# Cross-attention and feed-forward layer: key turns moved into the score stage, a small load split in quarters, and a new order of loads on one DMA queue

## The edit

Three things are changed. The four key units of the second sequence leave the head loop: one runs after `scores(0)`, three after `scores(1)`, each in a PSUM bank of its own, and one of them is copied out by VectorE instead of ScalarE; the first sequence's units go to heads 13, 14, 15 and behind the loop. The high and low parts of the small query weights (`qr_b`) are made in quarters instead of halves. And SyncE issues the loads in another order: `w_o` and `w_uv` ahead of the second spread, and two feed-forward loads ahead of each of the last three spreads. `values(0)` also moves behind `scores(3)`, and VectorE's steps follow that.

```diff
-UNIT_HEADS = (9, 10, 11, 12, 13, 14, 15, H)
+UNIT_HEADS = (13, 14, 15, H)
+QR_PARTS = 4
+QR_HIGHS = (1, 3, 7, 10)
+QR_LOWS = (2, 4, 8, 11)
+FFN_BETWEEN = {1: (0, 1), 2: (2, 3), 3: (4, 5)}
...
 # SyncE
-                for s in range(STEPS):
-                    hs = slice(wo_heads(s)[0], wo_heads(s)[-1] + 1)
-                    sp.dma_start(wo[:, hs, :], a["wo"][:, hs, :]).then_inc(wo_in[s], 16)
-                    spread(s)
+                for s in range(2):
+                    load_out_heads(s)
+                spread(0)
+                sp.wait_ge(win_in[1], 16)
+                for s in range(2, STEPS):
+                    load_out_heads(s)
                 load(uv[:, :, :], "uv", uv_in)
-                load(down_s[:, :], "down_s", ds_in)
-
+                spread(1)
                 sp.wait_ge(l_mm, H)
                 sp.wait_ge(r_mm, H // 2)
                 sp.wait_ge(edge_ok, 1)
                 for s in range(SEQS):
                     sp.wait_ge(tab_out[s], 16)
                     sp.wait_ge(mean_ok, s + 1)
-                for c in range(IC):
-                    if c == IC - 5:
-
-                        sp.wait_ge(key_mm, SEQS * UNITS)
-                        for s in range(STEPS):
-                            sp.wait_ge(gath[s], gathered(s))
+                for s in range(1, STEPS):
+                    if s > 1:
+                        spread(s)
+                    for c in FFN_BETWEEN.get(s, ()):
+                        load(ffn_raw[c][:, :], f"ffn_w{c}", ffn_in[c])
+                sp.wait_ge(key_mm, SEQS * UNITS)
+                for s in range(STEPS):
+                    sp.wait_ge(gath[s], gathered(s))
+                for c in range(6, IC):
                     load(ffn_raw[c][:, :], f"ffn_w{c}", ffn_in[c])
+                load(down_s[:, :], "down_s", ds_in)
...
 # TensorE, after the heads
-                turn_keys(*divmod(UNIT_HEADS.index(H), UNITS))
+                turn_keys(0, UNIT_HEADS.index(H))
                 scores(0)
+                turn_keys(1, 0)
                 scores(1)
+                for u in range(1, UNITS):
+                    turn_keys(1, u)
                 turn_probs(0)
                 scores(2)
                 turn_probs(1)
+                scores(3)
                 values(0)
-                scores(3)
                 scores(4)
...
 # ScalarE, after the heads
+                take_keys(1, 0)
                 exps(0)
+                take_keys(1, 1)
+                take_keys(1, 3)
+                exps(1)
                 take_probs(0)
-                exps(1)
...
 # VectorE, after the heads
-                for s in range(3):
+                for s in range(STEPS):
                     window(s)
+                    if s == 1:
+                        take_keys(1, 2)
+                    if s == STEPS - 1:
+                        take_values(0)
                     probs(s)
-                take_values(0)
-                window(3)
-                probs(3)
-                window(4)
-                probs(4)
```

More of the change, by code:

```diff
@@ L62 @@
 GATHER = 112
-UNIT_HEADS = (9, 10, 11, 12, 13, 14, 15, H)
+UNIT_HEADS = (13, 14, 15, H)
 TURNS = ((0, 5), (5, WIN))
 UNITS = 2 * len(TURNS)
-CHECKS = {0: (0,), 2: (1,), 4: (2,), 6: (3, 4), 8: (5,), 10: (6, 7), 12: (8, 9), 14: (10,)}
-ROUNDS = {1: (0,), 3: (1,), 5: (2,), 7: (3,), 9: (4, 5), 11: (6,), 13: (7, 8), 15: (9, 10)}
+CHECKS = {0: (0,), 2: (1, 2), 4: (3,), 6: (4, 5), 8: (6,), 10: (7, 8), 12: (9,), 14: (10,)}
+ROUNDS = {1: (0,), 3: (1,), 5: (2, 3), 7: (4,), 9: (5, 6), 11: (7,), 13: (8, 9), 15: (10,)}
 LEAD = 3
@@ L266, in build @@
         small, idx_ok, edge_ok, dq_twice, uq_low = sems("small idx_ok edge_ok dq_twice uq_low")
-        rot_cs, rot_ok, key_mm, key_ok = sems("rot_cs rot_ok key_mm key_ok")
+        rot_cs, rot_ok, key_mm, key_ok, key_dve = sems("rot_cs rot_ok key_mm key_ok key_dve")
         s_mm, s_red, s_in, s_max, s_sub, s_exp, s_sum, s_inv, s_pn, pf_ok = sems(
@@ L323, in gathered, with key_unit @@
             return 16 * (SG + sum(g * GQ < LQ < (g + 1) * GQ for g in step_groups(s)))
-        def key_unit(u):
-            return u // len(TURNS), range(*TURNS[u % len(TURNS)]), 6 + u % 2
+        def key_unit(s, u):
+            return u // len(TURNS), range(*TURNS[u % len(TURNS)]), 4 + u if s else 6 + u % 2
         with nc.Block() as block:
@@ L348, in load_heads, with load_out_heads @@
                     sp.dma_start(w[:, hs, :], a[name][:, hs, :]).then_inc(done[i], 16)
+                def load_out_heads(s):
+                    hs = slice(wo_heads(s)[0], wo_heads(s)[-1] + 1)
+                    sp.dma_start(wo[:, hs, :], a["wo"][:, hs, :]).then_inc(wo_in[s], 16)
                 def load_context(s, half):
@@ L550, in rope @@
                         pe.wait_ge(qr_in[i // (H // 4)], 16)
-                        pe.wait_ge(qr_lo, i // (H // 4) + 1)
+                    if i % (H // 2 // QR_PARTS) == 0:
+                        pe.wait_ge(qr_lo, i // (H // 2 // QR_PARTS) + 1)
                     if i >= 2:
@@ L557, in turn_keys @@
                 def turn_keys(s, u):
-                    part, offsets, b = key_unit(u)
+                    part, offsets, b = key_unit(s, u)
                     if u == 0:
@@ L564, in turn_keys @@
                         pe.wait_ge(rot_ok, 2 * s + 2)
-                    if s * UNITS + u >= 2:
-                        pe.wait_ge(key_ok, s * UNITS + u - 1)
+                    if s == 0 and u >= 2:
+                        pe.wait_ge(key_ok, u - 1)
+                    if s == 1 and u == 2:
+                        pe.wait_ge(key_ok, UNITS)
                     for n, j in enumerate(offsets):
@@ L578, in scores @@
                         pe.wait_ge(l_ok, H)
-                    pe.wait_ge(key_ok, UNITS if (s + 1) * ST <= LQ else SEQS * UNITS)
+                    if (s + 1) * ST <= LQ:
+                        pe.wait_ge(key_ok, UNITS)
+                    else:
+                        pe.wait_ge(key_ok, SEQS * UNITS - 1)
+                        pe.wait_ge(key_dve, 1)
                     for g in range(SG):
@@ L764, in _ @@
                     if h in UNIT_HEADS:
-                        turn_keys(*divmod(UNIT_HEADS.index(h), UNITS))
+                        turn_keys(0, UNIT_HEADS.index(h))
                     if h == 1:
@@ L936, in _ @@
                         take_latent(h - 1)
-                    if h in (1, H // 2):
-                        high_rest(qr_2, qr_b, h // (H // 2), 2, qr_b_in, qr_hi)
+                    if h in QR_HIGHS:
+                        high_rest(qr_2, qr_b, QR_HIGHS.index(h), QR_PARTS, qr_b_in, qr_hi)
                     if h in UNIT_HEADS:
-                        take_keys(*divmod(UNIT_HEADS.index(h), UNITS))
+                        take_keys(0, UNIT_HEADS.index(h))
                 for i in range((H - ROPE_LAG + 1) // 2, H // 2):
@@ L943, in _ @@
                 take_latent(H - 1)
-                take_keys(*divmod(UNIT_HEADS.index(H), UNITS))
+                take_keys(0, UNIT_HEADS.index(H))
+                take_keys(1, 0)
                 exps(0)
+                take_keys(1, 1)
+                take_keys(1, 3)
+                exps(1)
                 take_probs(0)
-                exps(1)
                 take_probs(1)
@@ L1094, in take_rope, with take_keys @@
                     dve.tensor_copy(q_rope[0:R, :, 2 * i + 1], ps[R:P, ROPE_BANKS[i % 2], 0:TOK]).then_inc(r_dve, 1)
+                def take_keys(s, u):
+                    _, offsets, b = key_unit(s, u)
+                    n, j0 = len(offsets), offsets[0]
+                    dve.wait_ge(key_mm, s * UNITS + u + 1)
+                    dve.tensor_copy(k_rope[0:R, j0:j0 + n, s * LQ:(s + 1) * LQ],
+                                    ps[0:R, b, 0:n * LQ].rearrange("p (j t) -> p j t", j=n)).then_inc(key_dve, 1)
                 def window(s):
@@ L1195, in _ @@
                         rope_sum(1)
-                    if h in (2, H // 2 + 1):
-                        low_rest(qr_2, qr_b, h // (H // 2), 2, qr_hi, qr_lo)
+                    if h in QR_LOWS:
+                        low_rest(qr_2, qr_b, QR_LOWS.index(h), QR_PARTS, qr_hi, qr_lo)
                     if h >= ROPE_LAG and h % 2:
```

## What the kernel has to compute

```python
# x: (16, 100, 512); kv (context): (16, 361, 512); seg_id: (16, 100), values 0..255
def xattn(q, kv, seg_id, W_kvc, W_dq, W_uq, W_qr, W_uk, W_kr, W_uv, W_o):
    kv_c, q_c = kv @ W_kvc, q @ W_dq                    # 128 and 192 wide
    q_nope = (q_c @ W_uq) ...                            # 16 heads of 128
    q_rope = rope((q_c @ W_qr) ...)                      # 16 heads of 64
    k_nope, v = (kv_c @ W_uk) ..., (kv_c @ W_uv) ...
    k_rope = rope(kv_c @ W_kr)
    scores = (q_nope . k_nope + q_rope . k_rope) / sqrt(192)
    good = (k_ids <= seg_id) & (k_ids >= seg_id - 8)     # a window of 9 keys per query
    attn = softmax(where(good, scores, -1e30))
    return (attn @ v) @ W_o

def ffn(x, gate_w, up_w, down_w, gate_s, up_s, down_s):  # inner width 1408, ternary weights
    return ((silu((x @ gate_w.T) * gate_s) * ((x @ up_w.T) * up_s)) @ down_w.T) * down_s

x = x + xattn(layernorm(x), ctx, itok, ...)
x = x + ffn(layernorm(x), ...)
```

## Baseline

| what | us |
|---|---|
| median of 3 runs | 138.65 |
| the profiled execution's own time | 138.84 |
| its span on the slowest core | 137.0 |
| spans of the 8 cores | 131.8 to 137.0 |
| TensorE busy, matmul (share of the span) | 125.0 (91%) |
| VectorE busy | 77.3 (56%) |
| ScalarE busy | 60.6 (44%) |

### One profiled run, no edit

One profiled execution on the slowest core, in us unless ns is written; L12 is line 12 of the kernel. 1 busy time (PEld: TensorE's weight loads), 2 busy tenths in 40 slices (PEclk: granted clock), 3 DMA queues, 4 the chain that ended last, 5 costly groups with the idle time before them and its releaser, 6 DMA issues.

```text
span 137.0 us, 2221 instructions; the slowest of 8 cores (131.8 to 137.0 us)
## 1 busy us (share of the span) xinstructions
PE 125.0 (91%) x781; PEld 116.9 (85%) x781; DVE 77.3 (56%) x191; ACT 60.6 (44%) x124; POOL 23.7 (17%) x31
## 2 busy tenths in 40 slices
PE   6969999989399999799999999999999999999940
PEld 6959899789399989799998999999988989889820
DVE  0008572767325534786844333636786797867772
ACT  3010454647157770230556559599416543333300
POOL 8903109132399300000000000000011000000000
PEclk9999999999869999999999999999999999999997
DMA  3999999807988994899999999990000000000004
GB/s 86 197 315 291 313 133 329 260 34 190 274 169 295 258 266 113 249 287 314 276 323 312 313 319 350 335 416 32 0 2 2 0 0 5 0 0 0 0 5 124
DMA packets 8696, 24.62 MB, mean 180 GB/s; under 512 B 1114, under 2 KB 3140, under 8 KB 8420
## 3 DMA queue, kind: packets, MB, share of 16 engines
q1 hardware_dynamic: 7690, 21.44, 51.7%
q0 software_dynamic: 288, 1.55, 4.1%
q10 hardware_dynamic: 706, 1.46, 3.7%
HBM read 22.51 MB, written 1.02 MB: 172 GB/s over the span
## 4 chain that ended last, share of the span: by engine, by line
PE 66%; DMA 20%; DVE 6%; issue 2%; ACT 2%; POOLq 1%; POOL 0%; ACTq 0%; SPq 0%; DVEq 0%
PE ps L642 16%; PE ps L685 12%; DMA kv_table<-tab 9%; PE ps L700 7%; PE ps L587 7%; DMA windows_ctx<-ctxT_dram 6%; DMA windows<-kv_table,idx 5%; PE ps L614 4%; PE ps L634 4%; PE ps L480 3%; PE ps L569 3%; PE ps L602 2%; PE ps L546 2%; PE ps L539 2%; DVE x_rows L1250 1%
## 5 line engine op out<-in xcount | busy, mean ns | idle before, releaser
L642 PE MATMUL ps<-out_head,w_o 128*128 128x200 f32 x128 | 24.0, 333 | 0.0
L642 PEld LDWEIGHTS ps<-out_head,w_o 128*128 128x128 f32 x128 | 21.9, 190 | 0.2 <-issue 0.2
L685 PE MATMUL ps<-x_normT,ffn_hi 128*128 128x400 f32 (+1 forms) x96 | 17.9, 333 | 0.0
L685 PEld LDWEIGHTS ps<-x_normT,ffn_hi 128*128 128x128 f32 x96 | 16.4, 189 | 0.8
L844 ACT ACTIVATE low_halves<-ffn_raw 128x1536 bf16<-128x1536 uint16 x11 | 16.3, 1477 | 0.3
L1022 DVE TENSOR_REDUCE q_nope<-ps 128x200 f32<-128x400 f32 x16 | 9.1, 574 | 12.3 <-PE ps L539 12.2
L415 POOL TENSOR_TENSOR ln_rstd<-ln_var,ln_power 100x1 f32<-100x1 f32 x4 | 2.3, 582 | 62.4 <-DVE ln_var L992 62.4
L853 ACT ACTIVATE q_lat<-ps 128x200 f32<-128x200 f32 x16 | 8.0, 515 | 8.7 <-PE ps L546 8.7
L700 PE MATMUL ps<-ffn_hi,hidden_parts 128*100 128x512 f32 x44 | 11.7, 394 | 0.0
L1034 DVE CAST ffn_hi<-ffn_raw 128x1536 fp32r<-128x1536 f32 x11 | 10.2, 952 | 1.2 <-ACT low_halves L844 1.2
L496 PE MATMUL ps<-warm 128*128 128x200 f32 x38 | 9.5, 409 | 1.1 <-DVE warm L1171 1.1
(11 more groups left out here) (127 smaller groups left out, 221.1 us busy)
## 6 DMA issues: line engine op xcount, KB each, us to landing
ffn_raw<-ffn_w_dram SPq DMA_DIRECT2D x11, 768.0 KB, 18.6
w_o<-wo_dram SPq DMA_DIRECT2D x4, 768.0 KB, 7.1
windows_ctx<-ctxT_dram SPq DMA_DIRECT2D x4, 384.0 KB, 10.1
w_uq_a<-uq_a_dram SPq DMA_DIRECT2D x4, 256.0 KB, 13.6
w_ukT<-ukT_dram SPq DMA_DIRECT2D x4, 256.0 KB, 14.7
w_o<-wo_dram SPq DMA_DIRECT2D x1, 1024.0 KB, 7.4
w_uv<-uv_dram SPq DMA_DIRECT2D x1, 1024.0 KB, 7.7
gathered<-windows SPq DMA_DIRECT2D x24, 36.0 KB
```

The source lines that it names most:

```text
L642: last = pe.matmul(bank(4 + m), wo[:, h, m * P:(m + 1) * P], oh[h % 2][:, :], start=(h == 0), stop=(h == H - 1), skip_group_check=True)
L685: last = pe.matmul(ps[:, which * LEAD + c % LEAD, 2 * LQ * seqs.start:2 * LQ * seqs.stop], wt[:, at:at + P], rounded_or(exact, x1T[:, k, s ...
```

## A guess before measuring

The prediction took the last values product, waiting for its spread behind queued loads, as the bound. 138.65 us plus 6.7 for the shift and 1 for the clock gave 146.4; it predicted 146 us, range 137 to 150.

## Timing with the edit

The kernel now needs 8.1% more time.

The changed kernel takes 150.74 us, the median of 4 runs (149.75 to 152.16), beside 139.18 us for the kernel before (4 runs too); the ratio is 1.081, 95% interval 1.069 to 1.093. That is 11.6 us slower. The profiled execution took 152.16 us, its slowest core 150.2 us.

What follows compares the result with a forecast made beforehand.

Steps and rivals of the forecast that it cites:

- What bounds the kernel: At the last values product: it needs the last spread, queued behind bulk loads on SyncE's queue, so TensorE waits there.
- The last spread lands at 76 to 79 us, a shift of 6.7 us: Before the last values product, begun near 70.3 us before: landing at 77 us shifts it about 6.7 us.
- 39 to 43 us: SyncE's queue from 36.4 us on: 11.4 MB takes 39 us at 298 GB/s, likely up to 43 us.
- The clock costs 1 us more: After the long idle ahead of the last values: slow clock, 0.57 over 4 us, about 1 us more than before.
- TensorE alone gains 2.4 us: From the heads to the second scores: earlier scores and moved key turns gain about 2.4 us, all lost in the wait.
- The other side: At the spreads: small packets pass the large loads, values never wait, 136.3 us; faster by over 1% had chance 0.25.

## Review

### Why the prediction was right in direction and mechanism, and too small in size

*What bounds the kernel: the last values product would wait for its spread behind the loads.* Right, and it is the main cause. The change puts two feed-forward loads ahead of each of the last three groups of small key copies (the spreads) in SyncE's program and on its one DMA queue. With this order alone, put into the kernel before, it took 151.62 us; with the order put back alone in the changed kernel, 138.93 us; before, 139.18 us; changed, 150.74 us. So the order of loads accounts for all of the 11.6 us, and the waits stand ahead of the last values in the timeline (2.76 and 3.73 us on the slowest core). It is waiting in line: with the feed-forward loads issued behind the spreads the time was 141.43 us, with the spreads on GpSimd's queue 142.12 us. The line already shows in the issue: on the slowest cores the last spread went out by 72.3 us in the changed kernel, by 60.0 us before, by 62.5 us with the loads behind it and by 53.7 us on GpSimd's queue, where a copy then still took 10.6 us to land.

*The last spread lands at 76 to 79 us, a shift of 6.7 us.* This term was mis-sized, and it is the step that failed above all. The landing came at 81.0 us on the slowest core, a shift of 10.8 us from 70.2; in the mean of the 8 cores the last values start 8.4 us later. Counted from the landing of the first gathered windows, where the estimate started its 39 to 43 us, it took 46.5 us on the slowest core. The estimate divided all bytes in the queue by the rate of all 16 engines (11.4 MB at 298 GB/s are 38.3 us and not 39, which changes little), and that part came out: the slowest core's 16 engines were done with full work near 74 us, 39.5 us after that start. But then the DMA share stood at 0.53, 0.49 and 0.52 for three microseconds and ran out over four more: part of the engines still had work, and the landing came only when the last of them was done. These 7 us were missing from the sum. With two thirds of the small packets taken out of the spreads, the half-busy stretch shrank to at most 2 us and the time fell from 150.74 to 146.63 us.

The Trainium skill, DMA: Bandwidth & Descriptors, section "Why a DMA increments its semaphore by 16 and not by 1", says that a DMA runs on the largest number of engines, up to 16, that divides the outermost size of both of its sides. For a copy of a spread, from 8 tokens to 72 rows, that is 8, and the trace's half of the engines agrees with it.

*The clock costs 1 us more.* Too little (4 us at 0.57 would by themselves be 1.7 us): from the last values to the second pair of head outputs the kernel before took 4.4 us (70.2 to the row below), the changed one 6.7 us (81.02 to 87.71), at a granted clock of 0.50 up to 86 us. That is 2.3 us.

```profile
74.59 0.50 PE L634 MATMUL ps<-o_lat,w_uv 128*128 128x200 f32 x2
```

With both terms as measured the sum closes: 10.8 + 2.3 = 13.1 us, beside 13.2 us between the profiled slowest cores (137.0 and 150.2 us; between the medians it is 11.6 us).

*TensorE alone gains 2.4 us, which vanishes in the wait.* This step failed too: there was no such gain to lose. With the old order of loads the changed heads gave a ratio of 0.998 (0.986 to 1.010). The wait for the gathered windows was replaced on several cores by one for the query weights w_uq_a or w_ukT, whose last quarters are issued only once those windows have landed (2.82 and 2.26 us on the slowest core), with the same half clock behind it. The prediction had the first of these waits, until about 39 us (38.3 measured), and left out the second, until 42.9 us. With the old order of loads the scores started 0.9 us earlier in the mean, and the four key turns moved into their stage made it 0.85 us longer.

*The other side: small packets don't wait out the large loads, 136.3 us.* They do wait: on SyncE's queue the last one landed 8.7 us after its issue, and on GpSimd's queue too a copy took 10.6 us; there it was in time because it was issued earlier.

### What to carry to other kernels

A small transfer that stands behind bulk loads in one engine's program is issued late and lands late (here by 12.3 and 10.8 us), so bulk loads that nothing needs yet belong behind the last small transfer that the compute path waits for, even where that leaves the DMA engines partly idle for a moment (a share of 0.24 from 60 to 64 us with the feed-forward loads behind the spreads). Another engine's queue helps where the small transfer can be issued earlier there. To forecast a landing, count the work of the engines that carry the small transfers, not the bytes over the rate of all engines. A wait that is taken off the path is a gain only if the next datum on the path lands earlier too.
